# Identity products ahead of the segment counts and behind the gate mixture's router, and a first depooling bias by products of all rows

**Profile.** One profiled execution on the slowest core, in us unless ns is written; L12 is line 12 of the kernel. 1 busy time (PEld: TensorE's weight loads), 2 busy tenths in 40 slices (PEclk: granted clock), 3 DMA queues, 4 the chain that ended last, 5 costly groups with the idle time before them and its releaser, 6 DMA issues.

```text
span 1002.1 us, 17365 instructions
## 1 busy us (share of the span) xinstructions
PE 940.9 (94%) x6700; PEld 707.9 (71%) x6700; DVE 607.2 (61%) x1289; ACT 489.9 (49%) x1120; POOL 346.9 (35%) x439
## 2 busy tenths in 40 slices
PE   7999999999898899999999999999999989899999
PEld 4556889985575689994433347777768876678998
DVE  7786743468876652230899986544666467853222
ACT  2564444447635554434766634434435547733443
POOL 4752089955317300000366853222120026410000
PEclk9799999999999999999999999999999999999999
DMA  6700011100010001103000001000000000001011
GB/s 121 218 10 12 1 43 43 33 22 2 2 43 1 12 30 34 43 11 126 0 1 0 1 0 44 1 1 1 1 1 1 1 2 2 4 9 37 28 43 33
DMA packets 32180, 25.49 MB, mean 25 GB/s; under 512 B 3612, under 2 KB 28384, under 8 KB 31843
## 3 DMA queue, kind: packets, MB, share of 16 engines
q1 hardware_dynamic: 32099, 24.39, 8.6%
HBM read 23.85 MB, written 0.52 MB: 24 GB/s over the span
## 4 chain that ended last, share of the span: by engine, by line
PE 67%; DVE 22%; issue 6%; POOL 2%; ACT 2%; POOLq 0%; DVEq 0%; ACTq 0%
PE banks L911 19%; PE banks L888 14%; DVE work L1529 5%; PE banks L368 4%; DVE banks L1522 4%; PE banks L359 3%; PE banks L1741 3%; PE banks L1733 3%; DVE work L533 2%; PE banks L391 2%; PE banks L1755 2%; PE banks L1792 2%; PE banks L1780 2%; PE banks L41 1%; DVE work L525 1%
## 5 line engine op out<-in xcount | busy, mean ns | idle before, releaser
L967 ACT ACTIVATE work<-banks,keep 128x512 f32<-128x512 f32 x236 | 157.0, 688 | 174.0 <-PE banks L888 173.9
L911 PEld LDWEIGHTS banks<-keep,work 128*128 128x128 f32 x1888 | 220.8, 192 | 6.1 <-ACT work L967 0.7
L911 PE MATMUL banks<-keep,work 128*128 128x128 f32 x1888 | 222.7, 275 | 0.6 <-ACT work L967 0.6
L1057 DVE SCALAR_TENSOR_TENSOR keep<-banks,keep 128x128 f32<-128x128 f32 x256 | 72.4, 344 | 177.0 <-PE banks L911 176.3
L888 PE MATMUL banks<-rounded 128*128 128x512 f32 x672 | 172.8, 404 | 3.5 <-DVE rounded L1026 2.0
L888 PEld LDWEIGHTS banks<-rounded 128*128 128x128 f32 x672 | 122.1, 190 | 30.6 <-issue 4.1
L700 ACT ACTIVATE work<-banks,work 128x128 f32<-128x128 f32 (+1 forms) x448 | 121.7, 387 | 36.0 <-DVE work L525 28.6
L150 POOL TENSOR_TENSOR keep<-keep 128x4 f32<-128x4 f32 x26 | 26.7, 1028 | 229.8 <-DVE keep L129 211.7
L1595 POOL TENSOR_TENSOR work<-work,keep 128x1024 f32<-128x1024 f32 x31 | 73.3, 2369 | 62.2 <-DVE work L1529 62.2
L525 DVE TENSOR_REDUCE work<-banks 128x8 f32<-128x1024 f32 (+1 forms) x64 | 68.9, 1077 | 35.5 <-PE banks L359 32.4
L368 PE MATMUL banks<-keep,work 128*128 128x128 f32 (+1 forms) x448 | 64.0, 284 | 10.9 <-DVE work L533 10.7
(11 more groups left out here) (292 smaller groups left out, 1393.0 us busy)
## 6 DMA issues: line engine op xcount, KB each, us to landing
keep<-in_L_ffn_w_dram SPq DMA_DIRECT2D x32, 256.0 KB, 3.1
keep<-in_L_ffn_W_dram SPq DMA_DIRECT2D x16, 256.0 KB, 3.0
keep<-in_L_xattn_Wkv_dram SPq DMA_DIRECT2D x1, 2048.0 KB, 9.0
keep<-in_L_ffn_expert_w_dram SPq DMA_DIRECT2D x8, 128.0 KB, 2.3
keep<-in_L_ffn_expert_w_dram SPq DMA_DIRECT2D x1, 1024.0 KB, 5.6
keep<-in_L_attn_conv_w_dram SPq DMA_DIRECT2D x1, 1024.0 KB, 7.6
keep<-in_ctx_dram SPq DMA_DIRECT2D x1, 960.0 KB, 8.3
keep<-in_x_dram SPq DMA_DIRECT2D x2, 256.0 KB, 3.5
```

The lines of the kernel that those rows point to most:

```text
L911: m = pe.matmul(k.ps[:, self.bank(n, j), j * P:(j + 1) * P], k.hT[n % 2][:, c, j * P:(j + 1) * P], w2[c], start=c == 0 and self.kind != "d ...
L967: act.activation(k.hT[n % 2][:, c, :], k.ps[:, c, :], self.func, bias=bias, scale=scale)\
L1057: ins = dve.scalar_tensor_tensor(acc[:, t, :], k.ps[:, self.bank(n, j), j * P:(j + 1) * P], k.w[:, 8 * t + e:8 * t + e + 1], acc[:, t, :], ...
```

**Timings so far.**

| | us |
|---|---|
| median of three runs | 1002.85 |
| the profiled execution's own time | 1003.97 |
| its span, from the first to the last instruction | 1002.1 |
| TensorE busy in the span | 940.9 |
| VectorE busy | 607.2 |
| ScalarE busy | 489.9 |
| POOL busy | 346.9 |

**Task.**

```python
x = x + rope_attention(layernorm(x), W_Q, W_K, W_V, W_O)          # layer 0
x = x + depool(layernorm(x), ctx, lens, W_in, b_in, g_res, g_init)
x = x + relu_experts(layernorm(x), ...)
...
x = x + packed_attention(layernorm(x), w_qkv, w_out)              # layer 3
x = x + depool(layernorm(x), ctx, lens, W_in, b_in, g_res, g_init)
x = x + gate_experts(layernorm(x), Wg, bg, W1, b1, W2, b2)

# depool: h = rmsnorm(embeds) @ W_in.T + b_in, plus one row of a filtered
# context for each token; the row number counts the segment ends up to the token
boundary_mask = zeros.at[batch, cumsum(lens) - 1].set(1)
plug = clip(cumsum(boundary_mask) - 1, 0, plen - 1)
# gate_experts: probs = sigmoid(x @ Wg + bg); weights = probs * (probs > 0.5)
# sum over 8 experts of weight * (relu(x @ W1 + b1) @ W2 + b2)
```

**Change tried.** Three edits. Five identity products are put ahead of the segment counts of the first attention, into the same bank as the four that already stand behind the counts. Four identity products are put behind the first half's router logits in the gate mixture, into the PSUM bank of the second layer of item 1 (which begins later, with a product that overwrites). And the first depooling's bias product takes the identity as the stationary operand and all 128 rows of the bias tile as the moving one. No wait, no load and no semaphore is added or taken away.

```diff
@@ -259,6 +259,7 @@
             self.setup.tensor_rows(pe)
         self.scores(pe, 1)
         if self.setup:
+            spin(k, pe, PT0, 5)
             self.setup.tensor_counts(pe)
             spin(k, pe, PT0, 4)
         if self.kind == "packed":
@@ -824,6 +825,8 @@
                     self.route_logits(pe, 1)
                 elif self.routed:
                     self.route_logits(pe, 0)
+                if self.kind == "gate":
+                    spin(k, pe, PT0 + 1, 4)
                 if self.kind == "gelu":
                     self.route_logits(pe, 1)
             if self.kind == "dense":
@@ -1164,7 +1167,7 @@
         if self.setup:
             k.arrived(pe, "wide")
             pe.wait_ge(*self.setup.pickT_ready.upto(2))
-            pe.matmul(k.ps[:, self.banks[h], :], k.ones[0:1, :], bcast(k.wide["b_in0"][0:1], 1, 4), start=True, stop=True)
+            pe.matmul(k.ps[:, self.banks[h], :], k.ident, bcast(k.wide["b_in0"], 1, 4), start=True, stop=True)
```

**Effect.** Change in run time: -0.72%.

The changed kernel took 994.26 to 997.01 us in four runs, median 995.49; the kernel before, beside it, 1002.51 to 1005.68, median 1003.56. The medians lie 8.07 us apart, where 8.1 had been forecast. The ratio on record, 0.9928 with a 95% interval of 0.9908 to 0.9948, puts the gain at 7.2 us (5.2 to 9.2). The profiled execution took 997.01 us around a span of 995.1.

What follows compares the result with a forecast made beforehand. TensorE, busy 94% of the span, bounds the kernel and is hurt where its clock halves. Gains of 5.3 + 1.6 + 1.2 = 8.1 us take the median from 1002.85 to 994.8 us; range 992.0 to 1000.0.

Steps and rivals of the forecast that it cites:

- Part 1: First attention: five products in the 1.66 us gap ahead of the counts keep the clock full, gaining 5.3 us.
- Part 3: First depooling: bias by all rows instead of one prevents the clock's fall behind it, gaining 1.2 us.
- its own time I take as unchanged: First depooling's bias products: all rows take the same 1.98 us as one row, within 0.1 us either way.
- Part 2: Gate mixture: four products behind the router bring item 2's first layer from 4.62 to 3.00 us, gaining 1.6 us.
- third rival: Low clock turns up elsewhere behind the first attention: 996.5 to 998.3 us, or 993.1 if the fall at 303 goes; chance 0.13.
- new stretches of 0.5 later in the trace: Sign that the prediction is wrong: half clock appearing at later places; one such stretch costs up to 1.75 us.
- the first attention decides: without it, at most 2.8 us are left: Without the first attention's gain, only the router products' 1.6 us and the bias edit's 1.2 us remain.
- the rule: Clock follows how busy TensorE was recently, so the first depooling's bias edit gives nothing: 996.0 us; chance 0.08.
- The slow rival: First attention: the fall is put off, not prevented, and the low stretch lasts longer, to 1009 us; chance 0.05.

Runs made afterwards that it cites:

- e10: e8 without the five identity products ahead of the counts; median 999.18 us, 4.5 us above e8.
- e12: e8 with the bias by one row again; four executions 995.14 to 995.54 us, one 996.24.
- e11: e8 without the four products behind the gate mixture's router; two executions 994.95 and 994.99 us, three 995.92 to 996.20.
- e2: Kernel before plus only the four identity products behind the gate mixture's router; ratio 0.9978 (0.9958 to 0.9998).
- e3: Kernel before with only the bias changed to products of all rows; ratio 0.9998 (0.9966 to 1.0031), executions in two groups, 996.31 to 998.73 and 1004.68 to 1010.42 us.
- e1: Kernel before plus only the five identity products ahead of the counts; median 999.40 us beside 1002.73, ratio 0.9969.
- e5: Changed kernel with the bias by one row again; median 998.31 us, ratio to the kernel before 0.9965.
- e9: The changed kernel again, unaltered, for more executions; median 996.20 us against 1002.69 for the kernel before, ratio 0.9945.
- e4: Kernel before with nine products behind the counts instead of four, none ahead; ratio 0.9993 (0.9976 to 1.0010).
- e8: Changed kernel with more identity products at three thin places of later attentions; 11 of 12 executions 994.50 to 995.05 us, ratio to the kernel before 0.9935.
- e7: Changed kernel with two products ahead of the counts instead of five; median 995.32 us in nine executions.

**Why the prediction was right, and where it was not.**

The sum was right because its steps were nearly right, in the profiled execution. Starts are compared between the earlier trace rows and the rows after.

- **Part 1, 5.3 us.** The seventh scores moved from 45.97 to 40.63, 5.34 us. Of this 0.37 stood already at the counts (27.18 to 26.81), ahead of everything that part 1 touches, so the part gave 4.97. POOL's keys were the last wait, 0.48 us for the forecast 0.6. e10 confirms the size over executions: 5.2 to 5.7 us for a low stretch of 14 us, and 4.5 between the medians.
- **Part 3, 1.2 us.** From the bias (95.87 to 90.19, 5.68 us earlier) to the identity products behind the stage (105.89 to 98.89, 7.00 earlier) it is 1.32 us, and from the stage before the bias 1.42 (12.00 to 10.58, e12 above). The size was nearly right and its working partly wrong: "its own time I take as unchanged", with 0.1 us either way, missed the 0.39 us that come without any fall. The other 1.03 us are the fall, which the one-row products had in three of six profiles and in at most one of e12's five executions.
- **Part 2, 1.6 us.** From item 2's first layer (902.67 to 897.28, 5.39) to item 3's (911.50 to 904.54, 6.96) it is 1.57 us. Between executions of e11 the fall costs 0.9 to 1.3.

```profile
904.54 2.98 PE L891 MATMUL banks<-rounded 128*128 128x512 f32 x12
```

- **What the sum left out.** 7.00 us were won by 98.89 and only 5.39 stood at 897.28. Between them the vanished low stretch at 303 gave 1.2 us, so that 8.22 stood at the last turn of the weights in the context attention (338.83 before, 330.61 after), and the new one, right behind it at 331.6 to 338.4, took 2.7 (348.05 to 342.55 behind it, 5.50). Hence the span fell by 7.0 us and not by 8.1. The prediction had this as its third rival, at 0.13, and named new stretches of 0.5 later in the trace as a sign of being wrong; this sign came. It should have been part of the forecast. The last turn of the weights, before and after:

```profile
338.83 0.62 PE L368 MATMUL banks<-keep,work 128*120 128x128 f32 x4 [1.57 <-DVE work L533]
```

```profile
330.61 0.62 PE L369 MATMUL banks<-keep,work 128*120 128x128 f32 x4 [1.57 <-DVE work L534]
```

The step that failed is one on which the sum was built without saying so: that the low stretches of one profile belong to the program. They belong to the execution. Of the profiles without products in the first gap and without more behind it (before, e2, e3, e10), three fell there and e3 did not; of the nine with products ahead of the counts (after, e1, e5 to e9, e11, e12) none did. At the gate's router, without its products, it is four of five (before, e1, e3 and e11 fell, e4 did not), with them none of nine. That is what parts 1 and 2 do: they lower the chance of a fall at these places, and the median follows because every execution of the kernel before had low time somewhere (none reached a mean clock of 1.000). Over executions, low time shows in ten of 12 without part 1 (e10) and in three of five without part 2 (e11), against none of 12 with both (e8). For part 3 the same count, one of five (e12), shows nothing. That the median came out within 1 us of the forecast owes something to luck: e9's is 996.20, and by the two ratios the gain is 7.2 and 5.5 us.

For the same reason "the first attention decides: without it, at most 2.8 us are left" holds only where the execution has its fall there; e3's first group, without part 1, is at 996.31 to 998.73, and its profiled execution, 996.91, has none there.

On the one-row products the rule and the trace were weighed against each other before. Of six profiles with the one-row bias, three show a fall right behind it (before, e2, e4), of eight with all rows none. In the Trainium skill, "TensorE: Matmul & The Clock Gate", section "Part 1: The HAM clock gate", the clock follows how busy TensorE has been; by that alone the edit would give nothing. In the kernel before TensorE was busy throughout and the clock fell, so the busy time of the profile is not all that counts there; but in the other three it did not fall, and in e12 at most one of five executions can have had such a fall. The profiles speak against the rule and e12 for it, in counts too small to settle it. That the edit would give nothing is wrong in any case: the 0.39 us come without the clock. The slow rival, a low stretch put off and drawn out, was not seen in the first attention in any profile with part 1. e3, e4 and e7 had executions slower than any counted one of the kernel before (up to 1010.42, 1006.63 and 1007.80 us); where their low time lay is open, as none of these was profiled.

**What to carry to other kernels.**

Before a dip of the clock in a profile is costed, look at the mean clock and the time of every run: if they differ, the profile is one draw, and a change is worth the price of a fall times the chance that it takes away, over all thin places together. Fill a thin gap with harmless products ahead of the instruction that waits, where the gap hides them (five cost nothing ahead of the counts and 1.1 us behind them), and fill all thin places, not those that one profile shows: three of them gave a gain with executions from 994.3 to 1000.9, and the rest brought 11 of 12 within 0.6 us of each other.

**What was not expected of the hardware.**

Executions of one unchanged program had 4 to 30 us of half clock and took from 996.7 to 1005.9 us. Once fallen, the clock came back after some 3.5 us at the first depooling (98.0 to 101.5 before), after 7 in three stages of e1, and only after 10 to 13.5 us in the first attention, with TensorE busy for 10.00 of 10.00 us in e10: being busy did not bring it back. What in the work there holds it down was not tried. And two bias products over one row took 0.39 us more of path than the same over 128 rows, in every profile without a fall behind them.
